# Four graph layers in one kernel: node stages in rounds of 512 nodes, maxima of both directions side by side, and scatters divided otherwise

### What does this kernel compute?

```python
# 3125 nodes x 256, 50000 edges sorted by dst; four graph layers, a layernorm of x + layer after each
def _L0_gnn_ref(x, ...):                      # two transformer layers over the edges
    h = x @ w_in + b_in
    for l in range(2):
        xn = layernorm(h)
        q, k, v = xn @ wq[l] + bq[l], xn @ wk[l] + bk[l], xn @ wv[l] + bv[l]
        scores = einsum('ehd,ehd->eh', q[dst], k[src]) * scale     # 8 heads, self edges too
        m = segment_max(scores, dst)
        ex = exp(scores - m[dst]);  z = segment_sum(ex, dst)
        agg = segment_sum((ex / z[dst])[:, :, None] * v[src], dst)
        h = h + agg @ wo[l] + bo[l]
        h = h + gelu(layernorm(h) @ w1[l] + b1[l]) @ w2[l] + b2[l]
    return h
# _L1: attention over src with x @ W (64 wide) and logits from Wl, Wr
# _L2: two hypergraph convolutions, that is four products with a 3125 x 3125 table of edge counts
# _L3: per-edge messages from node rows, edge_attr_4 and a radial factor from edge_attr_10
```

### Which lines change?

All node stages of a layer become one loop of nine rounds over groups of four windows: round t aggregates group t, runs the feed-forward of group t-1, and normalises and projects group t-2 for the next stage (`mix0`, `mix1`). Statistics and roots are taken by group. The hidden products alternate between two PSUM banks where four took turns, and four other banks serve all other products in turn. In the maxima both scans are started before either's handoff through TensorE; scores are turned, turned back and exponentiated in 7 pieces; the mask of padded edges is added as a bias (-1e30) when the self scores are copied, instead of a product after the exponential; the accumulator is cleared by ScalarE. Loads of value rows 1 and on wait for the last transpose of the maxima, whose buffers they share. On GpSimd the ordering scatters of columns 60 to 249 keep the addition, the other 201 become plain; the 391 counting scatters are divided 48 to the first layer and 343 to the second. The source places of the edges are worked out within the second layer's node stages.

```diff
@@ vector engine, node stages
-            aggregate(0)
-            for w in range(W + 1):
-                if w + 1 < W:
-                    aggregate(w + 1)
-                if w >= 1:
-                    u = w - 1
-                    V.wait_ge(*projected(name, u + 1))
-                    V.tensor_tensor(H[:, u, :], H[:, u, :], bank[2 + u % 2][:, 0:256], ALU.add).then_inc(taken.sem, 1)
-            name = f"ffn{l}"
-            ln_stats(name)
-            prepare(0)
-            for gr in range(7):
-                d.settle()
-                if gr < 6:
-                    prepare(gr + 1)
-                for w in range(gr * 4, min(gr * 4 + 4, W)):
-                    V.wait_ge(*projected(name, w + 1))
-                    V.tensor_tensor(H[:, w, :], H[:, w, :], bank[6 + w % 2][:, 0:256], ALU.add).then_inc(taken.sem, 1)
+            aggregate(group(0))
+            for t in ROUNDS:
+                now, before = group(t), group(t - 1)
+                if now:
+                    add_to_h("agg", now)
+                    stats_of(now)
+                aggregate(group(t + 1))
+                if l == 1 and t == 1:
+                    places_by_source()
+                if now:
+                    norm_group("ffn", t)
...
+                if before:
+                    add_to_h("ffn", before)
...
+                    stats_of(before)
+                for w in group(t - 2):
+                    finish(w)
+                if before:
+                    norm_group("next", t - 1)
@@ tensor engine, node stages
+            for t in ROUNDS:
+                now, before, last = group(t), group(t - 1), group(t - 2)
+                for w in before:
+                    turn_mixed("ffn", w)
+                for i, w in enumerate(now):
+                    turn_mixed("agg", w)
+                    if i:
+                        project_mixed("agg", w - 1, wo, ("agg", w - 1))
...
+                for j in range(8 if before else 0):
+                    m = 8 * (t - 1) + j
+                    if m >= 2:
+                        P.wait_ge(*ff_gelu(f"ffn{l}", m - 1))
                     for k in range(2):
-                        mm = P.matmul(bank[2 + j % 4][:, 0:n], w1[:, k, j * 128:(j + 1) * 128], XT4[:, gr % 2, k, 0:n],
+                        mm = P.matmul(bank[4 + j % 2][:, 0:n], w1[:, k, j * 128:(j + 1) * 128], XT4[:, (t - 1) % 2, k, 0:n],
                                       start=(k == 0), stop=(k == 1))
...
+                for w in last[0:2]:
+                    turn_mixed("next", w)
+                for w in before:
+                    b_ = free_bank(("ffn", w))
                     for j in range(8):
...
+                for i, w in enumerate(last):
+                    if l == 0:
+                        for k, wt in zip("qkv", (wq, wk, wv)):
+                            project_mixed("next", w, wt, (k, w))
...
@@ scalar engine, node stages: per round the copies, 8 gelus, roots_of("ffn", t), the finish, roots_of("next", t - 1)
+            for t in ROUNDS:
+                for j in range(8 if before else 0):
...
+                    S.activation(HT[:, j, 0:n], bank[4 + j % 2][:, 0:n], ACT.Gelu, bias=b1c[:, j:j + 1]).then_inc(ff_gelu.sem, 1)
...
+                roots_of("ffn", t)
...
+                roots_of("next", t - 1)
@@ maxima
-            V.tensor_tensor(SP8, blocked(SC[:, :, 0:8]), blocked(SC[:, :, 8:16]), ALU.max).then_inc(scan_in.sem, 1)
+            for g in range(7):
+                q, n = 4 * g, min(4, SB - 4 * g)
+                V.tensor_tensor(SP8[:, q:q + n], blocked(SC[:, :, 0:8])[:, q:q + n], blocked(SC[:, :, 8:16])[:, q:q + n],
+                                ALU.max).then_inc(scan_in.sem, 1)
...
-            for j in range(SB):
-                V.wait_ge(*back_turned(wn, j + 1))
...
-            V.wait_ge(*exp_made(wn, 1))
-            d.mark(V.tensor_tensor(SC[:, :, 8:16], SC[:, :, 8:16], FL.unsqueeze(2).to_broadcast([128, T, 8]), ALU.mult))
-            V.memset(ACC, 0.0).then_inc(acc_clear.sem, 1)
+            for g in range(7):
+                q, n = 4 * g, min(4, SB - 4 * g)
+                V.wait_ge(*back_turned(wn, g + 1))
+                s_ = blocked(SC)[:, q:q + n]
+                pv = bank[g % 4][:, 0:128 * n].rearrange("p (j b h) -> p j b h", b=16, h=8)
+                d.mark(V.tensor_tensor(s_[:, :, :, 0:8], s_[:, :, :, 0:8], pv, ALU.subtract))
+                V.tensor_tensor(s_[:, :, :, 8:16], s_[:, :, :, 8:16], pv, ALU.subtract).then_inc(back_read.sem, 1)
...
-                                 ACT.Copy).then_inc(self_edge.sem, 1)
+                                 ACT.Identity, bias=FL[:, 4 * i + k:4 * i + k + 1]).then_inc(self_edge.sem, 1)
...
-            S.activation(SC, SC, ACT.Exp).then_inc(exp_made.sem, 1)
+            S.activation(view(o_acc, W * 280), iota[:, 0:1].to_broadcast([128, W * 280]), ACT.Copy).then_inc(sums_clear.sem, 1)
+            for g in range(7):
+                S.wait_ge(*back_read(f"w{l}", g + 1))
+                S.activation(s_, s_, ACT.Exp).then_inc(exp_made.sem, 1)
@@ sync engine, value rows
             for i in range(G):
+                if i == 1:
+                    SY.wait_ge(*back_turned(f"w{l}", 7))
@@ gpsimd
+    ADDED_ROWS = range(60, 250)
+    COUNTING = {0: range(12), 1: range(12, KG)}
                 for c in range(C):
...
+                    if c in ADDED_ROWS:
                         GP.indirect_dma_start(
                             out=tg3[k], ..., compute_op=ALU.add).then_inc(ordered[k].sem, 16)
+                    else:
+                        GP.indirect_dma_start(
+                            out=tg3[k], ..., oob_is_err=False).then_inc(ordered[k].sem, 16)
...
-                for g in range(KG):
+            for g in COUNTING[l]:
```

More of the change, by code:

```diff
@@ L22 @@
 PADKEY = -100000.0
+MASKED = -1e30
 KS = 4
@@ L132, in program @@
     o_pb = take(T * 2)
-    o_misc = take(4 * T + 1280)
+    o_misc = take(4 * T + 1288)
     o_B = take(L + 8)
@@ L460, in load_layer @@
             load_w(bv, rows_bc(a["L0_gnn_bv"][l], 256))
+            with nc.allow_non_contiguous_dma(reason="small columns"):
+                load_w(g[:, 0, :], col(a["L0_gnn_ln1_g"][l]))
+                load_w(g[:, 1, :], col(a["L0_gnn_ln1_b"][l]))
+        def load_layer(l):
             load_w(wo, kview(a["L0_gnn_wo"][l]))
@@ L573, in sync_engine, with load_rows @@
-            if l == 1:
+            SY.wait_ge(*added(f"v{l}", T))
+            SY.wait_ge(*w_landed(W_LOADS[f"layer{l}"]))
+            def load_rows(ws):
+                for w in ws:
+                    if w >= 3:
+                        SY.wait_ge(*v_used(f"agg{l}", w - 2))
+                    SY.dma_start(VB[:, w % 3, :], KVT[w * 128:(w + 1) * 128, 256:512]).then_inc(v_in[w % 3].sem, 16)
+            load_rows(range(3))
+            load_w(w1, kview(a["L0_gnn_w1"][l]))
+            if l == 1:
+                SY.dma_start(at4.rearrange("p c k -> p (c k)"), a["attr"]).then_inc(attr_in.sem, 16)
@@ new lines, in sync_engine @@
+            load_rows(range(3, 5))
+            load_w(w2, a["L0_gnn_w2"][l].rearrange("(k p) n -> p k n", p=128))
+            if l == 1:
+                SY.wait_ge(*hidden_mm("v1", HIDDEN))
+                for k in range(KS):
+                    SY.wait_ge(*ordered[k](len(range(k, C, KS))))
+                for k in range(KS):
+                    SY.dma_start(view(o_q + k * 2 * T, 2 * T), flat(tg3[k][0:R2], T)).then_inc(t3_in.sem, 16)
+            load_rows(range(5, 8))
+            SY.wait_ge(*w_landed(W_LOADS[f"ffn{l}"]))
@@ L584, in sync_engine, with load_x @@
[L584 to L593, removed]
+                def load_x(g):
+                    ws = group(g)
+                    if g >= 2:
+                        SY.wait_ge(*ready("mix1", READY["next", group(g - 2)[-1]]))
+                    if g == 6:
+                        SY.wait_ge(*xx_clear("mix1", 1))
+                        SY.dma_start(XXR[0:NN - 3072, 0, 0, :], a["x"][3072:NN, :]).then_inc(xr_in[0].sem, 16)
+                    else:
+                        SY.dma_start(XXR[:, g % 2], a["x"][128 * ws[0]:128 * ws[0] + 512, :].rearrange("(w p) f -> p w f", p=128)
+                                     ).then_inc(xr_in[g % 2].sem, 16)
@@ L596, in sync_engine @@
+                load_rows(group(2))
+                SY.wait_ge(*index_made("l1", 1))
+                load_x(0)
+                for g in range(3, 7):
+                    load_x(g - 2)
+                    load_rows(group(g))
+                load_x(5)
+                load_x(6)
+        SY.wait_ge(*projected("mix1", 4 * W))
         for k in range(4):
@@ L1232, in vector_engine @@
             if l == 1:
-                V.wait_ge(*summed("v0", G))
+                for par in range(2):
+                    V.wait_ge(*tables_out[par](2 * len(range(par, W, 2))))
+                V.wait_ge(*w_landed(W_LOADS["layer1"]))
             for i in range(3):
@@ L1355, in vector_engine, with aggregate @@
-            prepare(0)
```

(195 more changed lines are left out.)

533 lines of the change are left out of this document (226 added, 307 removed).

### What did one profiled run look like?

One profiled execution on the slowest core, in us unless ns is written; L12 is line 12 of the kernel. 1 busy time (PEld: TensorE's weight loads), 2 busy tenths in 40 slices (PEclk: granted clock), 3 DMA queues, 4 the chain that ended last, 5 costly groups with the idle time before them and its releaser, 6 DMA issues.

```text
span 5370.8 us, 69767 instructions
## 1 busy us (share of the span) xinstructions
PE 4081.4 (76%) x19787; PEld 3073.6 (57%) x19787; DVE 2850.1 (53%) x6358; ACT 1601.5 (30%) x4856; POOL 3705.8 (69%) x3065
## 2 busy tenths in 40 slices
PE   4556663665976666399788777779999999988985
PEld 3433332443653333266455555558888888878885
DVE  6677777887156666688822578870000001225555
ACT  1122222663222222277322233320000000037764
POOL 4377778888875777888888577788888820037774
PEclk8866656998996666599997799989999999989998
DMA  8589995774236999577522467746666655547765
GB/s 266 176 269 304 306 303 105 162 162 61 1 45 223 311 309 312 126 168 167 101 24 18 129 189 190 191 83 140 153 144 139 147 152 150 152 141 205 207 201 148
DMA packets 691534, 910.54 MB, mean 170 GB/s; under 512 B 273877, under 2 KB 482820, under 8 KB 691032
## 3 DMA queue, kind: packets, MB, share of 16 engines
q0 software_dynamic: 297488, 385.75, 31.9%
q1 hardware_dynamic: 384098, 504.75, 31.2%
q10 hardware_dynamic: 9574, 15.52, 0.8%
HBM read 686.14 MB, written 219.58 MB: 169 GB/s over the span
## 4 chain that ended last, share of the span: by engine, by line
PE 33%; POOL 23%; issue 15%; DVE 14%; DMA 8%; SPq 3%; ACT 2%; DVEq 1%; POOLq 0%; ACTq 0%
POOL arena L759 23%; PE bank L2193 20%; DVE arena L1161 5%; DMA arena<-KVT,arena 3%; DMA VE<-arena 3%; PE bank L2095 3%; PE bank L1906 3%; PE bank L2105 3%; SPq L521 2%; DVE arena L1290 1%; DMA arena<-X1T,arena 1%; PE bank L1911 1%; SPq L517 1%; PE bank L2227 1%; DVEq L1161 1%
## 5 line engine op out<-in xcount | busy, mean ns | idle before, releaser
L2193 PE MATMUL bank<-arena 128*128 128x256 f32 x5000 | 1101.1, 380 | 1.7 <-DVE arena L1535 1.2
L759 POOL DMA_INDIRECT arena<-KVT,arena x832 | 818.3, 984 | 362.1 <-issue 238.5
L2193 PEld LDWEIGHTS bank<-arena 128*128 128x128 f32 x5000 | 945.0, 190 | 131.2 <-DVE arena L1535 2.0
L759 POOL DMA_INDIRECT arena<-YT,arena x416 | 413.3, 993 | 568.5 <-DMA YT<-arena 442.1
L812 POOL DMA_INDIRECT arena<-ATTR,arena x416 | 654.6, 1574 | 146.0 <-issue 146.0
L782 POOL DMA_INDIRECT sc<-arena x391 | 653.4, 1671 | 126.7 <-issue 110.3
L796 POOL DMA_INDIRECT ATT<-arena x391 | 653.3, 1671 | 125.6 <-issue 111.8
L2002 PE MATMUL bank<-arena 128*128 128x273 f32 x1664 | 455.1, 412 | 167.1 <-DVE arena L1290 117.2
L759 POOL DMA_INDIRECT arena<-X1T,arena x416 | 406.9, 978 | 170.8 <-issue 122.8
L2039 PE MATMUL bank<-arena 128*128 x832 | 320.2, 385 | 255.7 <-ACT arena L1689 211.3
L1243 DVE TENSOR_TENSOR arena<-arena,bank 128x256 f32<-128x256 f32 x832 | 293.5, 415 | 345.1 <-DMA arena<-KVT,arena 342.3
(11 more groups left out here) (302 smaller groups left out, 6406.4 us busy)
## 6 DMA issues: line engine op xcount, KB each, us to landing
VE<-arena SPq DMA_DIRECT2D x208, 512.0 KB, 5.4
arena<-VE SPq DMA_DIRECT2D x208, 512.0 KB, 3.6
arena<-ATT SPq DMA_DIRECT2D x250, 320.0 KB
arena<-AM SPq DMA_DIRECT2D x250, 320.0 KB
ATT<-arena POOLq DMA_DIRECT2D x25, 1600.0 KB, 6.3
arena<-ATT SPq DMA_DIRECT2D x75, 384.0 KB
AM<-arena SPq DMA_DIRECT2D x100, 256.0 KB, 2.5
arena<-KVT,arena POOLq DMA_INDIRECT x832
```

The costliest lines, as they stand in the source:

```text
L759: GP.indirect_dma_start(out=ring[:, i % n, k, :], out_offset=None, in_=table, in_offset=bass.IndirectOffsetOnAxis(ap=idx[:, 4 * i + k:4 * ...
L2193: mm = P.matmul(bank[j][:, 0:256], left[:, 128 * j:128 * (j + 1)], right[:, u, :], start=(u == 0), stop=(u == W - 1))
```

### How long did it take before?

| | before |
|---|---|
| median of 3 runs | 5379.91 us |
| the profiled execution, its own time | 5371.94 us |
| its span | 5370.8 us |
| TensorE busy | 4081.4 us (76%) |
| GpSimd busy | 3705.8 us (69%) |
| VectorE busy | 2850.1 us (53%) |
| ScalarE busy | 1601.5 us (30%) |
| mean granted TensorE clock | 0.866 |

### What did the forecast say?

TensorE's busy time was taken as the floor of the node stages. Gains of 54 + 79 there and 40 in the maxima make 173 us, less about 8 for value rows: 165 us off, 5215 us, range 5160 to 5280.

### Faster or slower?

Faster: a run takes 2.3% less time than it did.

The changed kernel takes 5263.44 us (median of 8 runs, 5259.15 to 5274.23) against 5388.02 us before (8 runs, 5377.15 to 5395.75): a ratio of 0.9772, 95% interval 0.9761 to 0.9783, or 124.6 us less. The forecast was 5215 us with a range of 5160 to 5280.

The account below looks back on a forecast made before the run.

Parts of the forecast that it names:

- TensorE's busy time is the floor of the node stages: Node stages: TensorE's busy time, 304.6 us and 296.1 us before, bounds them, somewhat lower in the second layer if the clock rises.
- the forecast of 305 us for the second layer: Second layer's node stages: about 305 us expected after the change, from 384 us, a gain of 79 us.
- filling, draining and handoffs cost some 35 us a layer: Node stages: filling, draining, handoffs within a round, fewer product banks and table switches together add some 35 us a layer.
- the 340 us that the forecast had: First layer's node stages: about 340 us expected after the change, from 394 us, a gain of 54 us.
- 133 had been forecast (54 + 79): Node stages: expected gains of 54 us in the first layer and 79 us in the second.
- two banks in turn for the hidden products instead of four, and table switches: Node stages: two product banks for four, and switches between root and gelu, counted within the 35 us a layer.
- the maxima would get 20 us shorter in each layer: Maxima between score and value pass: 20 us off the 81 us stage, twice, assuming both layers alike.
- 8 us would be lost on value rows loaded after the scans: Value rows: about 8 us lost because they now load only after the scan.
- GpSimd would not become the end: GpSimd's scatters: first layer's end at 1537 us, before the rows; second layer's counts end ahead of its node stage.
- 1.27 was taken from a gather: GpSimd's first-layer scatters: a plain scatter priced like a gather, 1.27 us each for 201 of them.
- not at 1575: First layer: rows expected ready near 1575 us, after GpSimd's scatters end at 1537.
- rounds might run in series and take the kernel to 5487 us: Rival, node stages: TensorE's and VectorE's times add up, 147 us more together, near 5487 us; slower given 0.04.

### Why was the prediction right in direction and 48 us too hopeful?

**The main cause.** The kernel got 124.6 us faster (5388.02 to 5263.44 us) mostly because the three node stages of each layer now overlap by groups, so that TensorE has products of one stage while another waits for VectorE and ScalarE. In the traces the node stages, from the end of a value pass to the next gather, went from 397.2 to 373.7 us in the first layer and from 385.3 to 336.1 us in the second, 72.7 us together. TensorE's idle time in them fell from 89 to 65 us and from 88 to 56 us. With the same groups run one stage after another the stages took 432.9 and 425.9 us and the kernel 5424.17 us, slower than before the change: without the overlap they are 76 us dearer than before (35.7 + 40.6), and the overlap pays back 149 us. The second cause is the shorter tail of the maxima, behind their scans: with the old tail put back the kernel took 37.3 us more.

**That TensorE's busy time is the floor of the node stages, somewhat lower in the second layer with a higher clock: right.** It was 304.7 us before and 308.7 us after in the first layer (clock 0.92 and 0.89), 296.1 and 279.6 us in the second (0.80 and 0.86). How far it would fall was not worked out: the forecast of 305 us for the second layer, less 35 us, leaves 270 us, 10 us less than was measured.

**That filling, draining and handoffs cost some 35 us a layer: wrong, and the step that failed.** The idle time of TensorE is 64.6 us in the first layer (373.3 - 308.7) and 56.1 us in the second (335.7 - 279.6). In the first, part of it is VectorE's splitting of the scaled queries into three bf16 parts, 6.2 us in one go, placed where banks of later products wait behind it. With the four splits before the last moved into VectorE's idle time of the next round, the first node stages took 351.9 instead of 373.7 us, 12 us from the 340 us that the forecast had; the kernel took 5249.18 us. What remained there by the trace: 9.4 us until the first aggregate, 9.1 us until the first norm, up to 3 us in each round before ScalarE's copies, 4 us for the norm of the last window alone and 8.4 us for the last split. In the second layer the first 41 us hold 24 us of idle TensorE (a load of the edge attributes that VectorE waits 6.4 us for is in them), and the last 35 us hold 15 us. These were read and not tested. In sum the node stages gave 72.7 us where 133 had been forecast (54 + 79). The time came out only 48 us too high since the maxima gave 8 us more and the value rows cost 4 us less than forecast; and 8 of the 48 us are no miss of the change, since the forecast was counted from 5379.91 us and the kernel before took 5388.02 us in the comparison.

**That two banks in turn for the hidden products instead of four, and table switches, would add to it: hardly seen on the path, and not tested.** The 32 hidden products of a whole group take 13.7 us before and after where the clock is high. ScalarE's table loads rose from 3 to 15 in the first node stages, 1283 ns each, 19 us, but the gelu's load falls where TensorE has its first products of the round to do. Where the norm of the last window waits for its root, one load stands in the path, 1.28 us of the 4 us above. The Trainium skill's page "ScalarE: Activation LUTs", section "What ACT_TABLE_LOAD costs", states about 1283 ns for the load itself, beside a drain; for the load the trace agrees.

**That the maxima would get 20 us shorter in each layer: right in kind, a little small.** They got 24.6 and 23.1 us shorter (96.5 to 71.9 and 96.8 to 73.7 us). The tail carries it: with 26 single pieces, one exponential, the mask as a product and the clear on VectorE put back, the kernel took 5300.76 us, 37.3 us more, and the maxima were 19.7 and 16.2 us longer. The scans side by side, which the change is named for, gain 3 us a layer by the trace: from the start of the first long scan to the end of the last it took 35.1 us before and 32.3 us after. The four long scans take 7.1 us each on VectorE in either form; only the handoffs between them could shrink.

**That 8 us would be lost on value rows loaded after the scans: too much.** The value passes got 1.1 and 2.7 us longer.

**That GpSimd would not become the end: right, with a slip in the price.** Its first-layer scatters ended at 1577 us, not 1537. A plain scatter took 1.15 us busy and 0.35 us of idle on average, 1.51 us, where 1.27 was taken from a gather. The rows came later as well, at 1610 us and not at 1575, so GpSimd still idled 32.4 us: by these figures rows at 1575 us would have come 2 us ahead of the last scatter. In the second layer the counts ended 69.8 us before the next gather. That the queue has to be relieved at all is shown by the kernel with all scatters as before: 5285.07 us, 21.6 us more, since in the second layer the counts then ended right at the first gather, 20.5 us late.

**That rounds might run in series and take the kernel to 5487 us: it didn't happen.** Even with the overlap taken out, which makes the node stages 76 us longer than before where this case had 147, the kernel needed 5424.17 us.

### What carries over to other kernels?

Stages cut into groups can cost more than they save: each group brings its own statistics, root and handoffs, and without another stage's products under them the node stages here were 76 us longer than uncut. When such a pipeline falls short, list the waits of the engine that sets the pace inside one round, and look for a long burst of another engine that stands between a product and the release of its bank; it can often run a few steps later, in that engine's own idle time. When a stage is named for one idea, time its parts: here the tail brought 16 to 20 of the 24 us and the overlapped scans 3 us.

### What did the runs show of the hardware?

**A handoff costs TensorE twice, by the wait and by the clock behind it.** The same products took 279.6 us busy at a mean clock of 0.86 in the second node stages, and 318.0 us at 0.78 with the stages in series; in the first layer 308.7 us at 0.89 and 326.0 us at 0.86. Of the 149 us that the overlap is worth, 56 us (38.5 + 17.3) are thus the busy time itself, and the rest is idle time. In the first node stages, from 1258 to 1268 us, behind a pause of 9.1 us, the granted clock was 0.57 and four products took 1.71 us; from 1335 to 1346 us, behind products without a pause, it was 1.00 and twelve of the same took 2.59 us, 0.86 us for four: the two levels, 1.2 and 2.4 GHz. The Trainium skill's page "TensorE: Matmul & The Clock Gate", section "HAM oscillation — how this bites in real kernels", describes a loop in which each pause, there a wait for a DMA, puts the next products back at half clock; the trace agrees in kind, with pauses for other engines.

**A long scan of VectorE holds up GpSimd's scatters.** Timeline of VectorE and GpSimd in the changed kernel, in the first maxima (start, duration):

```profile
842.02 0.98 POOL L855 DMA_INDIRECT sc<-arena  x1 [0.30 <-issue]
842.45 14.07 DVE L1257 TENSOR_TENSOR_SCAN arena<-arena 128x3328 f32<-128x3328 f32 x2 [1.94 <-ACT arena L1785]
843.30 7.03 POOL L855 DMA_INDIRECT sc<-arena  x1 [0.30 <-issue]
850.64 6.67 POOL L855 DMA_INDIRECT sc<-arena  x1 [0.30 <-issue]
...
858.96 0.98 POOL L855 DMA_INDIRECT sc<-arena  x1 [0.30 <-issue]
```

A scatter of 0.98 us takes 6.7 to 7.0 us when a scan of 7.1 us runs, and 0.98 again when none does: about 6 us for each of four scans (the other two hold scatters for 6.73 and 6.93 us), some 24 us of the 48 us by which the plain scatters were dearer than forecast. An ordinary VectorE instruction does it too: beside the TENSOR_TENSOR of two 128x3328 inputs at 874.75 us, 3.62 us long, a scatter takes 3.42 us. The Trainium skill's page "SBUF — State Buffer", section "SBUF: two separate sides", has a rule for it: VectorE and GpSimd share a pair of ports under an exclusive lock, and where VectorE's instruction has two inputs in SBUF and GpSimd's reads SBUF, one of them waits for the other's whole instruction. The trace agrees with that: each scan has two such inputs, and each held scatter ends 0.8 to 0.9 us behind its scan. No run here took the scans away to show it.
